# A Mamba-2 layer with routed LoRA on one core: the step loop is rotated so that the sums of step s+1 come ahead of the out-projection of s

## What was changed

TensorE's loop is rotated: the sum of step s+1, with its state and diagonal products, is issued ahead of the out-projection of step s. `carry` (the carried state times C) moves ahead of the turn of y, and y is turned into `ps_x`, after xs of s+1 has been read from it. On ScalarE, `y_sq` and `mix_hi` move ahead of the gate, and the halves of `wo_hi` move from around the decay to places behind `y_sq` and behind `yt_hi`. VectorE makes `mix_lo` and `y_off` ahead of `yt_lo`. GpSimd makes `xd` and `xs_lo` first after y, its half of `wo_lo` later, and the low parts of the tiles of s+1 at the end of step s. Two conv tiles are now made in steps 1 and 5, before in steps 3 and 5.

```diff
-TILE_STEPS = [[("x1", 2)], [("x1", 3)], [("b", 0)], [("c", 0), ("x0", 0)],
-              [("x0", 1)], [("x0", 2), ("x0", 3)], [("x1", 0)], [("x1", 1)]]
+TILE_STEPS = [[("x1", 2)], [("x1", 3), ("b", 0)], [("c", 0)], [("x0", 0)], [("x0", 1)],
+              [("x0", 2), ("x0", 3)], [("x1", 0)], [("x1", 1)]]
 # TensorE, open_sum(g, s)
-                    pe.wait_ge(yt_lo_done, done(b, g, s, 1))
+                    if not (isinstance(g, int) and g == 0 and s == 0):
+                        pe.wait_ge(ysum_done, gate_step(b, g, s - 1))
+                def add_state(g, s):
...
+                def add_diag(g, s):
...
+                def turn_y(g, s, next_open):
+                    pe.wait_ge(y_done, done(b, g, s))
+                    if next_open:
+                        pe.wait_ge(xs_done, done(b, g, s + 1))
+                    for t in range(HT):
+                        last = nc.tensor.transpose(ps_x[:, chunk(t)], y[:, chunk(t)], ident[:, :])
+                    last.then_inc(y_turned, 1)
...
 # TensorE, body (add_state and add_diag hold what stood at the head of the step)
                 open_sum(0, 0)
+                add_state(0, 0)
+                add_diag(0, 0)
...
-                        pe.wait_ge(y_done, done(b, g, s))
-                        for t in range(HT):
-                            last = nc.tensor.transpose(ps_y[:, chunk(t)], y[:, chunk(t)], ident[:, :])
-                        last.then_inc(y_turned, 1)
+                        if more:
+                            carry(g, s + 1)
+                        turn_y(g, s, more)
 
                         for i, tile in enumerate(steps[s]):
-                            if i == 1:
-                                carry(g, s + 1)
...
-                        if not is_last(last_group, s) and len(steps[s]) < 2:
-                            carry(g, s + 1)
-                        if not is_last(last_group, s):
+                        if more:
                             open_sum(g, s + 1)
+                            add_state(g, s + 1)
+                            add_diag(g, s + 1)
 # ScalarE, body
+                        if more:
+                            make_decay(g, s + 1)
+                            hi_xs(g, s + 1)
+                        act.wait_ge(y_done, done(b, g, s))
+                        act.wait_ge(sq_done, done(b, g, s, 1))
+                        nc.scalar.activation(y_sq[:, :], y[:, :], ACT.Square, scale=GROUP_CH ** -0.5,
+                                             accum_out=ssq[:, s:s + 1]).then_inc(sq_done, 1)
                         if c == 0:
...
                             hi_wout(half_no(b, g, h), 0)
-                        if not is_last(last, s):
-                            make_decay(g, s + 1)
+                        if more:
+                            hi_mix(g, s + 1)
+                            silu_gate(ring_no(b, g, ("gate", s), last), ring_slot(b, ("gate", s), last), (s + 1) % 2)
+                        act.wait_ge(y_turned, done(b, g, s))
+                        nc.scalar.activation(yt_hi[:, :, :].rearrange("p t i -> p (t i)"), ps_x[:, :],
+                                             ACT.Copy).then_inc(yt_hi_done, 1)
                         if c == 0:
                             hi_wout(half_no(b, g, h), 1)
...
 # GpSimd, body, behind y: the order is now
+                            make_xd(g, s + 1)
+                            lo_xs(g, s + 1)
+                        if c2 in (1, 2):    # state_dec
...
+                        if c == 0:          # wo_lo[:, 2:4]
...
+                        for i in range(len(next_tiles(s, last))):
+                            lo_tile(tile_no(b, g, s + 1, i, last), tile_slot(b, s + 1, i, last))
 # VectorE, body: the order is now make_xs, take_params, make_mix, sum_out, wo_lo[:, 0:2],
 # lo_mix, y_off, yt_lo (from ps_x), var, make_bg, taps of the conv tiles, open_step, close_step
```

More of the change, by code:

```diff
@@ L662, in open_sum @@
                                          start=(t == 0), stop=False, skip_group_check=True)
+                def add_state(g, s):
+                    c = s % CHUNKS
+                    if s in (0, STEPS):
+                        pe.wait_ge(bg_kept, bg_no(b, g, CHUNKS - 1 + (CHUNKS if s else 0)))
+                    if c < CHUNKS - 1:
+                        if c > 0:
+                            pe.wait_ge(yoff_done, received(b, g, s))
+                        pe.wait_ge(xd_done, carried(b, g + s // STEPS, s % STEPS))
+                        nc.tensor.matmul(ps_s[:, :], bt[:, c, :], xd[:, :],
+                                         start=True, stop=True).then_inc(ds_ready, 1)
+                def add_diag(g, s):
+                    pe.wait_ge(mix_lo_done, done(b, g, s))
+                    pe.wait_ge(xs_lo_done, done(b, g, s))
+                    for j in range(HALF_HEADS):
+                        cols = slice(j * HEAD_DIM, (j + 1) * HEAD_DIM)
+                        for m, xx in ((mix_hi, xs_hi), (mix_hi, xs_lo), (mix_lo, xs_hi)):
+                            last = nc.tensor.matmul(ps_y[:, cols], m[:, j, :], xx[:, cols], start=False,
+                                                    stop=(m is mix_lo), skip_group_check=True)
+                    last.then_inc(ydiag_ready, 1)
+                def turn_y(g, s, next_open):
[5 more added lines that the diff above has]
+                    last.then_inc(y_turned, 1)
                 pe.wait_ge(conv_done, first_no(b, HALF_0_TILES - 1) - b)
@@ L677, in body @@
                         h, c = divmod(s, CHUNKS)
[L678 to L696, removed]
-                        if not is_last(last_group, s):
+                        more = not is_last(last_group, s)
+                        if more:
                             if s == CHUNKS - 1:
@@ L715, in body @@
                             if s == CHUNKS:
-                                pe.wait_ge(conv_done, tile_no(b, g, 3, 0, False) - b)
+                                pe.wait_ge(conv_done, tile_no(b, g, 2, 0, False) - b)
                             key = ("bg", s)
@@ L967, in ready_dx @@
                         return []
-                    return {4: [(0, 0, tile_no(b, g, 3, 1, last) - b, 2)], 5: [(0, 1, tile_no(b, g, 4, 0, last) - b, 2)],
+                    return {4: [(0, 0, tile_no(b, g, 3, 0, last) - b, 2)], 5: [(0, 1, tile_no(b, g, 4, 0, last) - b, 2)],
                             6: [(0, 2, tile_no(b, g, 5, 0, last) - b, 2), (0, 3, tile_no(b, g, 5, 1, last) - b, 2)],
@@ L985, in body @@
                         h, c = divmod(s, CHUNKS)
+                        more = not is_last(last, s)
+                        if more:
[5 more added lines that the diff above has]
+                                             accum_out=ssq[:, s:s + 1]).then_inc(sq_done, 1)
                         if c == 0:
@@ L990, in body @@
                             hi_wout(half_no(b, g, h), 0)
-                        if not is_last(last, s):
-                            make_decay(g, s + 1)
+                        if more:
+                            hi_mix(g, s + 1)
[3 more added lines that the diff above has]
+                                             ACT.Copy).then_inc(yt_hi_done, 1)
                         if c == 0:
                             hi_wout(half_no(b, g, h), 1)
[L995 to L1003, removed]
-                        act.wait_ge(y_done, done(b, g, s))
-                        act.wait_ge(sq_done, done(b, g, s, 1))
-                        nc.scalar.activation(y_sq[:, :], y[:, :], ACT.Square, scale=GROUP_CH ** -0.5,
-                                             accum_out=ssq[:, s:s + 1]).then_inc(sq_done, 1)
                         if c == CHUNKS - 2:
                             hi_load(wg_hi, load_no(b, g, 2 * h + 1), range(1))
-                        if not is_last(last, s):
-                            hi_mix(g, s + 1)
                         if s >= CHUNKS and not last:
@@ L1130, in body @@
                                                 ALU.mult).then_inc(y_done, 1)
-                        if steps[s] and c > 0:
-                            lo_tile(tile_no(b, g, s, 0, last), tile_slot(b, s, 0, last))
                         if not is_last(last, s):
[L1134 to L1140, removed]
                             make_xd(g, s + 1)
                             lo_xs(g, s + 1)
+                        if c2 in (1, 2):
+                            pool.wait_ge(state_done, carried(b, g, s))
+                            nc.gpsimd.tensor_tensor(by_head(state_dec[:, :]), by_head(state[:, :]),
+                                                    over_dim(chunk_dec[:, c2, heads(g, s + 1)]),
+                                                    ALU.mult).then_inc(state_decayed, 1)
+                        if c == 0:
+                            pool.wait_ge(wout_hi_done, 2 * half_no(b, g, h))
+                            nc.gpsimd.tensor_tensor(wo_lo[:, 2:4, :], load_raw[:, 2:4, :], f(wo_hi[:, 2:4, :]),
```

(18 more changed lines are left out.)

## The computation

```python
zxbcdt = layernorm(x) @ in_proj_w.T              # gate z (8192), conv channels (10240), dt (128)
xBC = silu(depthwise_conv4(xBC) + conv_b)        # x: 128 heads of 64; B, C: 8 groups of 128
dt = softplus(dt + dt_bias); xs = x * dt; Adt = -exp(A_log) * dt
L = exp(segment_sum(Adt))                        # within a chunk
Y_diag = ((C @ B^T) * L) @ xs                    # per head and chunk
states = B^T @ (decay_to_end * xs); states += carried over chunks
Y_off = (C @ states) * exp(A_cumsum)
y = (Y_diag + Y_off + D * x) * silu(z)
y = y * rsqrt(mean(y * y over the group's 1024 channels) + eps) * norm_w
x = x + layernorm(y @ out_proj_w.T)
x = x + layernorm(base(ln(x)) + top-2 routed LoRA(ln(x)))
```

## The kernel as it stood

| | |
|---|---|
| median of three runs | 1931.85 us (1930.9 to 1932.79) |
| profiled execution | 1935.81 us, span 1934.0 us |
| TensorE busy | 1774.6 us, 92% |
| ScalarE busy | 1512.6 us, 78% |
| VectorE busy | 1450.4 us, 75% |
| GpSimd busy | 1133.9 us, 59% |
| granted TensorE clock, mean | 0.978 |
| TensorE busy in 400 to 600 us | 194.09 us of 200 |
| chain that ended last | ScalarE 33%, VectorE 28%, issue 22%, TensorE 10% |

### One profiled run, no edit

The page is one execution under the profiler, slowest core; times in us unless marked ns, Lnnn a source line. Parts: engine busy times, 40 slices in busy tenths (PEclk is TensorE's granted clock), DMA queues, the critical chain, the costliest instruction groups (busy, mean ns, idle before and its releaser), DMA issues.

```text
span 1934.0 us, 33050 instructions
## 1 busy us (share of the span) xinstructions
PE 1774.6 (92%) x10664; PEld 1362.3 (70%) x10792; DVE 1450.4 (75%) x1945; ACT 1512.6 (78%) x2278; POOL 1133.9 (59%) x840
## 2 busy tenths in 40 slices
PE   5799999999999999998677999999999999999876
PEld 3577777777777777766556777777777777777654
DVE  5668778787878777776667787877878777877765
ACT  3888888888888888887248888888888888888841
POOL 3366666566656666555334666666656676666551
PEclk9999999999999999999789999999999999999987
DMA  4112111212112211111221211222121121211110
GB/s 137 60 51 73 67 67 44 77 61 77 62 49 72 72 66 47 69 50 45 88 82 54 73 67 50 72 67 71 40 77 67 72 67 44 93 50 66 45 54 23
DMA packets 48827, 124.15 MB, mean 64 GB/s; under 512 B 15136, under 2 KB 15648, under 8 KB 40336
## 3 DMA queue, kind: packets, MB, share of 16 engines
q1 hardware_dynamic: 48784, 123.60, 18.7%
HBM read 120.39 MB, written 2.88 MB: 64 GB/s over the span
## 4 chain that ended last, share of the span: by engine, by line
ACT 33%; DVE 28%; issue 22%; PE 10%; DMA 3%; POOL 1%; DVEq 1%; ACTq 1%; SPq 1%; POOLq 0%
DVE conv L1224 14%; ACT L829 5%; ACT L934 4%; ACT mix_hi L944 4%; ACT decay L934 3%; ACT wg_hi L800 3%; DVE mix L1351 3%; DMA load_raw<-w_out 3%; ACT y_sq L1007 2%; ACT xs_hi L940 2%; PE ring L504 2%; ACT yt_hi L1002 2%; PE ring L505 2%; PE ring L506 2%; ACT conv L819 2%
## 5 line engine op out<-in xcount | busy, mean ns | idle before, releaser
L1224 DVE SCALAR_TENSOR_TENSOR conv<-ring,par,conv 128x511 f32<-128x511 f32 (+2 forms) x480 | 356.4, 746 | 55.9 <-ACT conv L819 44.3
L1129 POOL TENSOR_TENSOR y<-y_sum,gate 128x512 f32<-128x512 f32 x128 | 167.6, 1309 | 307.7 <-DVE y_sum L1381 285.5
L1069 POOL TENSOR_TENSOR tile_lo<-tile_raw,tile_hi 128x512 fp32r<-128x512 f32 x162 | 234.9, 1458 | 183.2 <-ACT tile_hi L792 183.2
L1351 DVE SCALAR_TENSOR_TENSOR mix<-decay,gram 128x1024 f32<-128x1024 f32 x128 | 236.1, 1844 | 77.5 <-ACT decay L934 77.1
L504 PE MATMUL ring<-xn_hi,tile_hi 128*128 128x512 f32 x648 | 274.3, 423 | 13.3 <-POOL tile_lo L1069 9.2
L1357 DVE TENSOR_TENSOR mix_lo<-mix,mix_hi 128x1024 bf16<-128x1024 f32 x128 | 197.0, 1539 | 84.9 <-ACT mix_hi L944 84.7
L506 PE MATMUL ring<-xn_hi,tile_lo 128*128 128x512 f32 x648 | 256.0, 395 | 0.0
L505 PE MATMUL ring<-xn_lo,tile_hi 128*128 128x512 f32 x648 | 255.0, 393 | 0.0
L504 PE MATMUL ring<-wg_hi,xn_hi 128*128 128x512 f32 x536 | 220.9, 412 | 4.7 <-POOL wg_lo L1077 3.1
L504 PE MATMUL ring<-wo_hi,yt_hi 128*128 128x512 f32 x512 | 216.3, 422 | 2.8 <-DVE yt_lo L1409 2.8
L825 ACT ACTIVATE x_cm<-conv 128x512 f32<-128x512 f32 x128 | 80.7, 631 | 175.5 <-DVE conv L1224 174.1
(11 more groups left out here) (180 smaller groups left out, 4506.0 us busy)
## 6 DMA issues: line engine op xcount, KB each, us to landing
tile_raw<-w_xbc SPq DMA_DIRECT2D x160, 256.0 KB, 2.6
load_raw<-w_gate SPq DMA_DIRECT2D x32, 1024.0 KB, 4.9
load_raw<-w_out SPq DMA_DIRECT2D x32, 1024.0 KB, 4.9
part<-x_in SPq DMA_DIRECT2D x2, 1024.0 KB, 5.7
rows_rhs<-cum_rows SPq DMA_DIRECT2D x128, 6.0 KB
rows_lhs<-cum_rows SPq DMA_DIRECT2D x128, 6.0 KB
load_raw<-w_base SPq DMA_DIRECT2D x2, 1024.0 KB, 4.9
x_cm<-x_in SPq DMA_DIRECT2D x2, 1024.0 KB, 5.2
```

The lines of the kernel that those rows point to most:

```text
L1069: nc.gpsimd.tensor_tensor(tile_lo[:, slot, :], tile_raw[:, slot, :], f(tile_hi[:, slot, :]), ALU.subtract).then_inc(tile_lo_done, 1)
L1129: nc.gpsimd.tensor_tensor(y[:, :], y_sum[:, :], gate[:, s % 2, :], ALU.mult).then_inc(y_done, 1)
L1224: ins = nc.vector.scalar_tensor_tensor(out=total[:, d:SEQ], in0=ring[:, bank, 0:SEQ - d], scalar=par[:, o + 3 - d:o + 4 - d], in1=total[:, ...
L1351: nc.vector.scalar_tensor_tensor(out=mix[:, :, :], in0=decay[:, :, :], scalar=1.0, in1=gram[:, c:c + 1, :].to_broadcast([P, HALF_HEADS, P] ...
```

## Timing with the edit

Run time went up by 2.4%.

The changed kernel takes 1977.38 us (median of four runs, 1976.12 to 1978.24), the kernel before, measured along with it, 1931.73 us: a ratio of 1.0236, 95% interval 1.0218 to 1.0253, slower by some 46 us. The profiled execution has a span of 1976.2 us at a mean granted clock of 0.977 (before: 1934.0 at 0.978). Instruction counts of TensorE are the same, and so is its busy time within 4.4 us (1774.6 before, 1779.0 after).

What follows compares the result with a forecast made beforehand. TensorE, busy about 194 of every 200 us, was taken as the limit, ScalarE's chain as nearly co-limiting. From 1932 us, minus 44 (`yt_lo` wait), plus 22 (`wo_lo`), plus 10 (`wg_lo`) gave 1920 us, range 1882 to 1968.

Steps and rivals of the forecast that it cites:

- The `yt_lo` wait leaves the path, up to 44 us go: TensorE's main loop, ahead of the next step's sums: its largest wait, 44.1 us in 44 waits, was to go.
- Only the out-projection, now last, needs `yt_lo`: TensorE's rotated step: y is turned into another bank, so the sums no longer wait for `yt_lo`; up to 44 us go.
- `wo_lo` is late by 0.7 us in 32 steps, 22 us: Steps opening a half: GpSimd's `wo_lo` ready at 9.4 us, TensorE at the out-projection at about 8.7; 22 us come back.
- `wg_lo` also starts later, 10 us: `wg_lo`, which also starts later in the changed order: some 10 us more set aside as a cost.
- ScalarE idles 0.8 us before `mix_hi` in most steps: ScalarE, `mix_hi` now ahead of the gate: about 0.8 us idle, taken as even against taps and `wo_hi` gains.
- its chain is the real limit, 1972 us: Strongest way to slower (slower: 0.40): ScalarE's chain limits, idle before `mix_hi` adds 2.5 us in each of 16 groups.

## Looking back

### Why the prediction was wrong

The prediction was 1920 us, 12 us faster, in a range of 1882 to 1968; measured were 1977 us, 46 us slower. The main cause: the rotation issues the state and diagonal products of the next step ahead of an out-projection that had stood in front of them, and TensorE now reaches them before their operands are there, in the two steps that open a half and in the last step of a group. Counted from the turn of x in step 0, the state product came 12.0 us later before, and TensorE is ready for it after 7.9 us now; `y_off` (the carried state's part of y), which it must wait for because both use one PSUM bank, takes 9.3 us. TensorE's waits inside the loop rose from about 70 to about 106 us (44.1 for `yt_lo`, 9.2 for `tile_lo`, 7.3 for y and some 9 more before; 45.4 for `y_off`, 22.4 for the kept B and C, 14.1 for `yt_lo`, 13.5 for `wo_lo` and some 10 more after), which is 36 of the 46 us by the trace; another 4 us are busy time.

The runs bear this out, with one part left open. With the conversions of the out-projection's weights left out of both kernels the distance was 35 us and not 46; with the state product of the next group also freed from waiting for three chunks of B that it doesn't read, 22 us; and with `y_off` also made ahead of `mix_lo`, 12 us. These three late operands are 33 of the 46 us. The remaining 12 us lie mostly in steps 1 and 3. About half of them is a wait for `yt_lo` ahead of the out-projection in step 3, 0.6 us a group, where the kernel before without the conversions has none; the rest was not traced to a cause.

Point by point:

- **"The `yt_lo` wait leaves the path, up to 44 us go."** The wait ahead of the sums did vanish, from 44.1 us to none. The error was to book it as a gain. It was the place where the late steps showed: with the conversions left out of the kernel before, it fell from 44.1 to 16.0 us and the kernel from 1931 to 1888 us. In the rotated order the same lateness shows at the next operand that TensorE asks for.
- **"Only the out-projection, now last, needs `yt_lo`."** This is the step that failed, for what it leaves out: it follows the consumer that moved back, and not the ones that moved forward. The state product needs `y_off`, and at the end of a group it was made to wait for all the kept B. Neither was in the sum. They cost 67.8 us of waits. And `yt_lo` itself still cost 14.1 us, in 22 places ahead of the out-projection, for which the sum had nothing.
- **"`wo_lo` is late by 0.7 us in 32 steps, 22 us."** The link is there, and most of it is hidden: in the changed kernel it shows as 13.5 us in 30 places, because TensorE has already stood for `y_off`. With `y_off` made early that wait went, and the out-projection waited 49.5 us in 28 places, 1.8 us each and not 0.7. In the groups where the clock stayed up, step 0 then took 15.02 us, as in the changed kernel. Two late links in one step don't add up, and freeing the first alone gave nothing.
- **"`wg_lo` also starts later, 10 us."** Its wait measured 1.9 us in two places, where it had been 3.1 us in four: nothing was added.
- **"ScalarE idles 0.8 us before `mix_hi` in most steps", and as the way to slower, "its chain is the real limit, 1972 us".** That time is near the measured one by luck: the mechanism isn't what happened. ScalarE waited 8.1 us for `mix` in the whole run. `mix` became faster, 1.39 us in the mean where it had been 1.84: 82 of 128 now begin ahead of the GpSimd piece that runs beside them and take 1.22 us (median), where before 108 of 128 began while a GpSimd piece was already running and took 1.87. And steps 2, 5 and 6 kept their length within 0.1 us. ScalarE began to wait for TensorE's exponents instead, in 54 places, 40.8 us, where it had been 4 places and 17.7 us.
- **The new deal of the conv tiles** was not priced. With the tiles dealt as before the changed kernel took 1969.6 us, 8 us less; of the steps only step 4 became shorter, by 0.7 us.

The Trainium skill says in "Perfetto Trace Analysis", section "Optimization Strategy", to find the gaps on the engine that limits and to make what ends them start sooner or complete faster. The trace agrees on the engine: TensorE's busy time is the same within 4.4 us in both kernels, and its waits carry the difference. In step 0 this change brought `y_off` 2.5 us sooner and moved the one who asks for it 4.1 us forward; leaving the conversions out, and so making the late work smaller, gained 43 us in the kernel before and 55 us in the changed one.

VectorE's part of the late chain is slower where GpSimd came first: in step 0 `mix_lo` began while GpSimd was at `state_dec` and took 2.06 us. The Trainium skill says in "SBUF — State Buffer", section "Who interferes with whom", that a VectorE instruction with two SBUF inputs contends with a GpSimd instruction that reads SBUF, and that the order of issue decides which of them blocks. The trace agrees: in the changed kernel the 66 `mix_lo` that began while a GpSimd piece was running took 2.06 us (median), the 62 with GpSimd idle 1.22, and the 82 `mix` that began first took 1.22 us though GpSimd worked beside them. VectorE's `wo_lo`, cut to 8 columns of each of its two rows, still took 1.13 us (median), each time begun while GpSimd was at work. No run here moved GpSimd's work away from `mix_lo` alone, so what this is worth in the kernel's time is not known.

### What to carry to other kernels

Before an order is rotated, write for every consumer that moves forward when its operands are ready and when it will now be asked for, both counted from one event, and not only for the one whose wait is to be removed. A wait on a saturated engine may be only the place where lateness shows: look whether the work behind it becomes less or merely stands behind another consumer. Where two operands are late in the same step, freeing the first only uncovers the second, so a run that frees one alone says little about either.

### What the runs showed of the hardware

A wait can be followed by a lower clock of TensorE, which adds to what it costs. With `y_off` made early, TensorE stood for 2.0 us in one piece ahead of the out-projection of step 0. In eight of the twelve middle groups its clock was then granted at about half, 1.2 GHz in place of 2.4, behind the wait. Busy time by stretch in that run (start:end, length, then busy us and count of TensorE, its weight loads, VectorE, ScalarE and GpSimd, granted clock, DMA share, GB/s): first a group in which the clock fell, the wait and what followed, then a group in which it didn't.

```profile
312.90:314.90 2.00, 0.06 (x2) 0.00 (x0) 1.20 (x2) 1.77 (x4) 2.00 (x2) 1.00 0.00 0
316.30:319.70 3.40, 3.15 (x9) 2.11 (x9) 1.24 (x3) 1.64 (x2) 2.26 (x2) 0.51 0.70 205
424.90:426.90 2.00, 0.09 (x3) 0.00 (x0) 1.16 (x2) 1.81 (x4) 2.00 (x2) 1.00 0.00 0
428.30:430.15 1.85, 1.78 (x9) 1.23 (x8) 0.95 (x3) 1.67 (x2) 1.80 (x2) 1.00 0.46 90
```

The matmuls of the out-projection in the two states:

```profile
315.79 0.40 PE L504 MATMUL ring<-wo_hi,yt_hi 128*128 128x512 f32 x1
316.02 0.39 PE L505 MATMUL ring<-wo_lo,yt_hi 128*128 128x512 f32 x1
...
317.40 0.63 PE L506 MATMUL ring<-wo_hi,yt_lo 128*128 128x512 f32 x1
317.83 0.63 PE L504 MATMUL ring<-wo_hi,yt_hi 128*128 128x512 f32 x1
```

They start 0.23 us apart at full clock and 0.43 us apart at half, and the step took 16.5 us in place of 15.0. The same wait of 2.0 us left the clock up in the other groups, so the wait's length alone didn't decide it. In the changed kernel, where the idle time of this step came in two pieces (1.58 and 0.41 us), all its middle groups kept step 0 at 15.0 us. With the wait for B narrowed the first piece was 2.07 us long, and the clock fell behind it in three of the twelve. No run changed the wait and nothing else.
